# A chunked GRU on eight cores: the past's gate biases of ten steps written by ScalarE in place of VectorE

## The diff under test

VectorE seeded the reset and update banks of the past for all steps below 15, and ScalarE those of later steps; the candidate's banks were ScalarE's from step 5 on. Now ScalarE seeds the reset and update banks from step 5 on as well, each in its instruction stream right behind its reading of the same gate for the step before. Ten steps times two banks, twenty instructions, change their engine. What they write is the same: the bias, 128 x 256 or, in steps 5 to 7, 128 x 260 in fp32.

```diff
 
         def vector_seeds(n, g):
 
-            return n < FULL_FROM and g != C or n <= START + 1
+            return n <= START + 1
 
         def after_prop(n):
```

## What the kernel has to compute

```python
def step(h, inp):
    x_t, prop = inp
    comb = jnp.concatenate([x_t, h], axis=-1)
    z = jax.nn.sigmoid(comb @ Wz + bz)
    r = jax.nn.sigmoid(comb @ Wr + br)
    comb2 = jnp.concatenate([x_t, r * h], axis=-1)
    h_cand = jnp.tanh(comb2 @ Wh + bh)
    h_new = (1.0 - z) * h + z * h_cand
    h_next = jnp.where(prop, jnp.tanh(h_new @ Wp + bp), h_new)
    return (h_next, h_new)
_, ys = jax.lax.scan(step, h0, (xs, do_prop))
...
return x + ys
```

## Where the time went without the edit

| | |
|---|---|
| median of 3 runs | 240.14 us (238.99 to 254.97) |
| the profiled execution: time, span of its slowest core | 240.59 us, 238.8 us |
| spans of the cores | 235.9 to 238.8 us |
| granted clock, mean of each core | 0.988 to 0.994 |
| PE matmul busy | 215.9 us (90% of the span), 6025 matmuls |
| DVE busy | 175.6 us (74%), 420 instructions |
| ACT busy | 150.2 us (63%), 383 instructions |
| POOL busy | 31.9 us (13%), 48 instructions |
| chain that ended last | PE 79%, DVE 9%, issue 3%, ACT 3%, DMA 3% |

### One profiled run, no edit

The page is one execution under the profiler, slowest core; times in us unless marked ns, Lnnn a source line. Parts: engine busy times, 40 slices in busy tenths (PEclk is TensorE's granted clock), DMA queues, the critical chain, the costliest instruction groups (busy, mean ns, idle before and its releaser), DMA issues.

```text
span 238.8 us, 13430 instructions; the slowest of 8 cores (235.9 to 238.8 us)
## 1 busy us (share of the span) xinstructions
PE 215.9 (90%) x6025; PEld 204.9 (86%) x6025; DVE 175.6 (74%) x420; ACT 150.2 (63%) x383; POOL 31.9 (13%) x48
## 2 busy tenths in 40 slices
PE   3499999989989999989879999999999997999970
PEld 1378888989989998989879999999999997999970
DVE  2457697567858787868788877788767898589771
ACT  3384576488868868875875647665566565476630
POOL 0010020022232422220000000000121122022200
PEclk9999999999999999999999999999999999999997
DMA  6999989100000000000000000000000002000011
GB/s 159 259 342 288 308 210 147 23 4 3 5 3 5 3 7 3 4 5 3 5 3 4 5 5 3 5 3 3 7 5 4 5 3 86 13 3 5 4 55 42
DMA packets 3082, 12.25 MB, mean 51 GB/s; under 512 B 464, under 2 KB 592, under 8 KB 2256
## 3 DMA queue, kind: packets, MB, share of 16 engines
q1 hardware_dynamic: 2304, 9.59, 12.5%
q0 software_dynamic: 576, 1.77, 4.6%
q10 hardware_dynamic: 144, 0.01, 0.0%
HBM read 12.07 MB, written 1.06 MB: 55 GB/s over the span
## 4 chain that ended last, share of the span: by engine, by line
PE 79%; DVE 9%; issue 3%; ACT 3%; DMA 3%; SPq 0%; DVEq 0%
PE own_bank L887 35%; PE past_bank L887 26%; PE own_bank L995 5%; PE own_bank L998 5%; PE own_bank L992 5%; PE spare L887 3%; DMA x_own<-x_own_in 3%; DVE peaks L644 2%; DVE h_hi L676 1%; ACT cand L431 1%; DVE taken L670 1%; DVE rh_hi L654 1%; DVE past_kept L725 1%; ACT r_gate L431 1%; DVE checks L840 0%
## 5 line engine op out<-in xcount | busy, mean ns | idle before, releaser
L887 PE MATMUL own_bank<-h_hi,w_store 128*128 128x65 f16 x1312 | 48.6, 193 | 2.8 <-DVE h_hi L705 1.4
L887 PE MATMUL past_bank<-past_x,w_store 128*128 128x64 f16 (+1 forms) x1248 | 49.7, 194 | 1.3 <-issue 1.2
L887 PEld LDWEIGHTS own_bank<-h_hi,w_store 128*128 128x128 f16 x1312 | 43.5, 97 | 3.9 <-issue 3.8
L887 PEld LDWEIGHTS past_bank<-past_x,w_store 128*128 128x128 f16 x1248 | 42.5, 98 | 1.9 <-issue 1.8
L887 PE MATMUL past_bank<-past_h,w_store 128*128 128x64 f16 x896 | 34.7, 194 | 0.0
L476 ACT ACTIVATE own_bank<-x_sums 128x260 f32<-128x260 f32 x84 | 32.3, 391 | 2.9 <-DVE x_sums L596 0.9
L887 PE MATMUL own_bank<-rh_hi,w_store 128*128 128x65 f16 x720 | 26.9, 193 | 4.3 <-DVE rh_hi L654 3.3
L887 PEld LDWEIGHTS past_bank<-past_h,w_store 128*128 128x128 f16 x896 | 30.0, 98 | 0.1
L887 PEld LDWEIGHTS own_bank<-rh_hi,w_store 128*128 128x128 f16 x720 | 23.9, 97 | 5.5 <-issue 5.1
L670 DVE SCALAR_TENSOR_TENSOR taken<-cand,z_gate 128x260 f32<-128x260 f32 x28 | 12.0, 430 | 18.4 <-ACT cand L431 18.4
L431 ACT ACTIVATE cand<-own_bank 128x260 f32<-128x260 f32 x28 | 10.7, 384 | 20.4 <-PE own_bank L887 20.4
(11 more groups left out here) (104 smaller groups left out, 354.5 us busy)
## 6 DMA issues: line engine op xcount, KB each, us to landing
ring<-w_in SPq DMA_DIRECT2D x6, 1024.0 KB, 14.5
past_x<-x_past_in POOLq DMA_DIRECT2D x4, 432.0 KB, 8.2
out<-y SPq DMA_DIRECT2D x2, 520.0 KB, 3.3
ring<-w_in SPq DMA_DIRECT2D x4, 256.0 KB, 8.0
x_own<-x_own_in SPq DMA_DIRECT2D x2, 272.0 KB, 5.2
x_own<-x_own_in SPq DMA_DIRECT2D x1, 544.0 KB, 10.0
marks<-marks_in SPq DMA_DIRECT2D x1, 69.5 KB, 9.9
vecs<-vecs_in ACTq DMA_DIRECT2D x1, 10.0 KB, 3.6
```

Of the source, the lines that this page charges most:

```text
L887: return nc.tensor.matmul(dst, weights, v, start=False, stop=True, skip_group_check=True)
```

## Measured

Change in run time: +1.4%.

| | before | after |
|---|---|---|
| median | 240.10 us | 243.19 us (242.96 to 244.26, 4 runs) |
| ratio after to before, 95% interval | | 1.0143 (1.0108 to 1.0178) |
| profiled execution: time, span of its slowest core | 240.59, 238.8 us | 242.96, 241.0 us |
| spans of the cores in it | 235.9 to 238.8 us | 238.9 to 241.0 us |
| granted clock, mean of each core | 0.988 to 0.994 | 0.988 to 0.994 |

What follows compares the result with a forecast made beforehand. TensorE was taken to bound steps 5 to 14. Three quads at 0.3 to 0.6 us make 0.9 to 1.8, less 0.2 for copies: net about 1.2 on 240.1, so 241.3 us, range 239.4 to 243.4.

Steps and rivals of the forecast that it cites:

- The step that failed: After a propagation, both seeds before the reset gate make it about 0.6 us late; 0.3 to 0.5 us reaches TensorE.
- The lateness: Reset gate about 0.6 us late after a propagation; not won back in the next two steps, but not piling up.
- the occupancy: In steps 5 to 14, ScalarE already works 3.85 to 3.97 us of a 4.50 us step.
- the price of 0.3 to 0.6 us for the four steps behind each propagation: Each of three quads of steps loses 0.3 to 0.6 us, together 0.9 to 1.8 us.
- The estimates of ScalarE's time: Engine time per step with the seeds: about 4.4 us for twelve instructions, 4.65 for fourteen, which also store past sums.
- VectorE's relief: About 0.4 us per seed off the path; copies no longer holding up the reset product gain 0.2 us in all.

## Looking back

### Why the prediction was wrong

**What was forecast, and the outcome.** The forecast was a small loss, 1.2 us; the kernel lost 3.1 us (ratio 1.0143, interval 1.0108 to 1.0178). The direction was right and the range held the time, but the loss was two and a half times what was forecast.

**The main cause.** ScalarE's own instruction stream sets the pace of the step that follows each propagation, and two more instructions there cost their full time. It was busy for 4.45 of 4.60 us in such a step already before the change; between the own candidate and the next reset gate it executes six others almost back to back, and five or six more from there to the next candidate, which is read once in each step. With the two seeds the way from candidate to candidate grew from 4.62 to 5.31, 4.50 to 5.19 and 4.66 to 5.19 us in the three such steps: 1.91 us. With VectorE still seeding the banks and ScalarE only executing twenty more writes, to an unused tile, the three numbers were 5.30, 5.18 and 5.19 us, so it is the load on ScalarE and not who writes the banks or when. With only the six seeds of those steps moved they were again 5.31, 5.19 and 5.19 us and the cores' spans grew by 2.05 us; with the other fourteen moved and these six left on VectorE they were 4.62, 4.50 and 4.66 us as before.

**The step that failed.** The prediction said that behind a propagation the reset gate would be about 0.6 us late, and that 0.3 to 0.5 us of that would reach TensorE. The lateness was well sized (3.02 us from the candidate to the gate in place of 2.32). What it costs was not: all of it arrived at the next candidate, 0.69 us twice and 0.53 once. The prediction followed the lateness on one way only, from the reset gate over the reset product to TensorE. On that way its 0.3 to 0.5 us came out, for a reason that it did not have: the candidate's matmuls started 4.07 us behind the last candidate in place of 3.74, 0.33 later, because the reset product happened to be 0.37 us shorter. The way that decides is the other one, and the prediction gave it no term: behind the gate ScalarE runs on without a pause, 2.30 us to the next candidate before the change and 2.29 after it. That it is ScalarE and not that other way was shown by writing the two seeds behind the reset gate: the gate was then early again, the candidate's matmuls ended 0.70 us before ScalarE came to the candidate, and the step still took 5.09 us, against 4.62 before the change. The profile had the row from which this could be read, the 4.45 us of 4.60, but the occupancy was taken from ordinary steps, where it was 3.85 to 3.97 of 4.50. The same error is in the price of 0.3 to 0.6 us for the four steps behind each propagation: from step 4 to 8, 8 to 12 and 12 to 15 the mean core lost 1.02, 0.70 and 0.38 us, 2.10 in all where 0.9 to 1.8 were forecast.

**The ordinary steps.** The estimates of ScalarE's time held: 4.4 us for a step of twelve instructions (4.45 and 4.46 measured, but 4.80 from step 10 to 11) and 4.65 for one of fourteen (4.61 and 4.62, where it had been 4.53). The lateness was not won back in the next two steps, as forecast: they changed by +0.08 and +0.09 us, and by -0.09 and +0.18. But moving the fourteen seeds of these steps alone still lengthened the spans by 1.5 us, of which the traced steps show 0.4 and a pause of VectorE in the last step 0.37; the remainder stays open.

**VectorE's relief.** 0.2 us was counted as a gain, since VectorE's copies would no longer hold up the reset product. They had not held it up: in the kernel before it starts 0.48 to 0.50 us behind the reset gate in the traced steps, with the last copy over by then, and 0.46 to 0.49 us behind it after the change. Behind a propagation the product did become shorter, 0.80 us before and 0.43 after in the first two of the three steps, but the copies have no part in that. It was 0.43 us also with VectorE copying and only ScalarE's load added, and 0.79 to 0.80 with no copy on VectorE there and the two seeds behind the reset gate. What goes with the 0.80 is the start, 0.16 us behind an operation of GpSimd; with the gate 0.70 us late the product starts 0.61 behind it, when that operation is nearly over. And since ScalarE was the later one there, the shorter product brought no time. In the kernel before (core 4):

```profile
52.60 0.67 POOL L396 TENSOR_TENSOR past_kept<-past_zh,past_h 128x256 f16<-128x256 f16 x1
52.77 0.80 DVE L654 TENSOR_TENSOR rh_hi<-r_gate,hist 128x260 f16<-128x260 f32 x1 [0.20 <-ACT r_gate L431]
```

In other steps the product now starts just behind an operation of GpSimd: in step 10 it takes 0.93 us on all eight cores.

```profile
78.63 0.67 POOL L396 TENSOR_TENSOR past_kept<-past_zh,past_h 128x256 f16<-128x256 f16 x1
78.66 0.93 DVE L654 TENSOR_TENSOR rh_hi<-r_gate,hist 128x260 f16<-128x260 f32 x1 [0.78 <-ACT r_gate L431]
```

This comes with ScalarE's load and not with VectorE's relief. With VectorE still seeding the banks and only ScalarE's load added, the rows of step 10 show the same, and the interval from step 10 to 11 was 4.80 us as with the change:

```profile
76.55 0.67 POOL L398 TENSOR_TENSOR past_kept<-past_zh,past_h 128x256 f16<-128x256 f16 x1
76.57 0.93 DVE L664 TENSOR_TENSOR rh_hi<-r_gate,hist 128x260 f16<-128x260 f32 x1
```

With the change in place but VectorE still executing twenty copies, to an unused tile in SBUF, these copies ran longer (0.96 us in place of 0.75 for two), GpSimd's operation beside them took 0.73 us in place of 0.67, and the product started just ahead of GpSimd's next one. It took 0.42 us, and the interval was 4.53 us in place of 4.81:

```profile
76.63 0.73 POOL L396 TENSOR_TENSOR past_zh<-past_z,past_h 128x256 f16<-128x256 f16 x1 [3.56 <-ACT past_z L444]
...
77.43 0.42 DVE L656 TENSOR_TENSOR rh_hi<-r_gate,hist 128x260 f16<-128x260 f32 x1
77.44 0.94 POOL L398 TENSOR_TENSOR past_kept<-past_zh,past_h 128x256 f16<-128x256 f16 x1
```

In these rows whichever begins first runs at its own length, and the other takes 0.3 us (GpSimd's) or 0.5 us (the product) more. The Trainium skill, page "SBUF — State Buffer", section "SBUF: two separate sides", describes this as an exclusive lock on a port pair that the two engines share, taken by the one that starts first; these rows agree with it.

**What the prediction did not have.** The kernel's checks at the end have a pause of 0.36 us on VectorE that was not there before, on all eight cores in both profiles of the change. With VectorE still executing its twenty copies, to the unused tile, the pause was gone, the step 10 to 11 was 0.28 us shorter, and the cores' spans were 0.47 us shorter than with the change on the same chip (239.07 against 239.54).

**The sum.** Between the two profiled executions the mean span of a core grew by 2.79 us: 2.10 from step 4 to step 15, nearly all of it in the three steps behind a propagation, 0.37 in the pause at the end, and 0.3 ahead of step 4 and behind step 15, where the cores of one kernel differ among themselves by more than that. On the second chip, over all runs, it grew by 2.71 us. The time of a run is that of its slowest core; its median grew by 3.1 us on the first chip and by 2.65 on the second.

### What to carry to other kernels

Before work is moved to an engine with a low share of busy time, find the step in which that engine is busiest, and follow its stream from one instruction on the critical path to the next: where it runs without a pause, each added instruction costs its full spacing, wherever in that stretch it stands. The Trainium skill, page "Perfetto Trace Analysis", section "Optimizing Scalar/DVE Operations", considers such a move to ScalarE when VectorE is saturated; here VectorE was busy 3.78 of 4.60 us in the step that decided and ScalarE 4.45, so that condition was not met. And an instruction that must wait for its neighbour to finish is dearer than its place in a busy table tells: 0.70 us for two seeds directly behind their reads, 0.47 for the same two behind something else.

### What the hardware showed that was not expected

- ScalarE's instructions of 0.37 to 0.40 us start 0.26 to 0.33 us apart where they do not depend on each other, and 0.39 to 0.43 where the second waits for the first. The nine instructions from the candidate up to the reset gate, after the change, have rows that sum to 3.36 us and fill 3.02.
- A reset product on VectorE took 0.43 us, 0.93 when it started 0.03 us behind a two-input operation of GpSimd, and 0.80 when 0.16 us behind. Starting 0.01 us ahead of it, it took 0.42 and GpSimd's took 0.94 in place of 0.67. With starts at most 0.01 us apart in the profile both outcomes occur: the product 0.43 and GpSimd's 0.96 us, or 0.95 and 0.67.
- Twenty instructions fewer on VectorE brought a pause of 0.36 us into its stream some 130 us later. It goes with the number of instructions ahead of it: none fewer, no pause in the checks or in the last step (three kernels); six fewer, at most 0.05 us; fourteen fewer, 0.37 us five instructions ahead of that place, on all eight cores; twenty fewer, 0.36 us at that place in three profiles. So in these kernels the pause moved with the length of the stream. What the engine does in it was not shown.
